# Reordering GpSimd's and TensorE's steps in a two-block convolution kernel: X1 ahead of the attention's product, the attention later and in the other bank, the masks' turn in step 1

**Trace summary.** How to read it: one execution, slowest core, us unless ns; L and a number is a source line. 1 busy time by engine, 2 the same in 40 slices (tenths; PEclk the granted TensorE clock), 3 DMA queues, 4 the chain that set the end, 5 groups by cost and what they waited for, 6 DMA issues and landing times.

```text
span 271.1 us, 6989 instructions
## 1 busy us (share of the span) xinstructions
PE 223.3 (82%) x2680; PEld 142.1 (52%) x2680; DVE 219.5 (81%) x517; ACT 187.1 (69%) x228; POOL 172.1 (63%) x248
## 2 busy tenths in 40 slices
PE   7769669698899888988998899889988996875640
PEld 3336335355566554755665566556655663644540
DVE  4797748998998999888989887897889788768182
ACT  4855539768787876697869786979697966533131
POOL 4357361626061718567777786868686859799872
PEclk9988979999999999999999999999999999997955
DMA  6999504100022502132125223422341233141224
GB/s 180 373 283 402 203 16 121 54 8 33 29 55 56 132 5 59 47 101 97 45 71 172 78 59 78 137 90 63 96 149 59 62 116 125 60 122 60 93 84 178
DMA packets 11975, 28.81 MB, mean 106 GB/s; under 512 B 2230, under 2 KB 3383, under 8 KB 11943
## 3 DMA queue, kind: packets, MB, share of 16 engines
q1 hardware_dynamic: 11797, 28.37, 32.4%
q10 hardware_dynamic: 146, 0.01, 0.0%
HBM read 21.76 MB, written 6.61 MB: 105 GB/s over the span
## 4 chain that ended last, share of the span: by engine, by line
POOL 29%; DVE 27%; PE 19%; issue 14%; ACT 5%; DMA 3%; SPq 1%; POOLq 0%; ACTq 0%; DVEq 0%
POOL X L442 7%; POOL o L437 7%; POOL o L424 7%; DVE bnst L653 7%; DVE RD L729 5%; DVE big L706 5%; PE big L969 5%; PE big L990 4%; DMA o<-in_w 3%; PE small L1028 3%; POOL r L416 2%; PE small L1041 2%; PE big L1060 2%; DVE gate L703 2%; DVE ve L682 1%
## 5 line engine op out<-in xcount | busy, mean ns | idle before, releaser
L990 PE MATMUL big<-S,w2t 64*64 64x392 f16 x1152 | 56.7, 338 | 7.0 <-DVE S L709 6.4
L969 PE MATMUL big<-E,w1t 64*128 64x392 f16 x576 | 55.4, 334 | 1.6 <-DVE w1t L804 1.5
L990 PEld LDWEIGHTS big<-S,w2t 64*64 64x64 f16 x1152 | 31.2, 108 | 28.2 <-DVE S L709 11.6
L558 ACT ACTIVATE round<-big 128x784 f16<-128x784 f32 x32 | 26.3, 820 | 22.8 <-PE big L990 22.8
L653 DVE BATCH_NORM_STATS2 bnst<-X 128x6 f32<-128x392 f32 x64 | 32.7, 553 | 9.6 <-POOL X L442 9.3
L424 POOL TENSOR_TENSOR o<-o,mask_b 128x784 f32<-128x784 f32 x15 | 27.9, 1860 | 18.4 <-ACT o L577 18.4
L1009 PE MATMUL big<-RD,wa 128*64 128x392 f16 x384 | 35.0, 331 | 5.6 <-issue 5.6
L969 PEld LDWEIGHTS big<-E,w1t 64*128 64x128 f16 x576 | 25.6, 95 | 24.3 <-issue 5.9
L1028 PE MATMUL small<-cs,o 128*112 128x130 f32 x224 | 33.6, 293 | 5.6 <-DVE o L749 3.8
L416 POOL TENSOR_TENSOR r<-ve,mhalf 128x1 f32<-128x1 f32 x16 | 9.8, 614 | 42.8 <-DVE ve L682 42.7
L1028 PEld LDWEIGHTS small<-cs,o 128*112 128x112 f32 x224 | 27.2, 181 | 14.5 <-issue 8.9
(11 more groups left out here) (131 smaller groups left out, 341.6 us busy)
## 6 DMA issues: line engine op xcount, KB each, us to landing
X<-in_x SPq DMA_DIRECT2D x16, 392.0 KB, 12.3
mask_b<-mask_rows SPq DMA_DIRECT2D x32, 196.0 KB, 3.5
out<-o SPq DMA_DIRECT2D x16, 392.0 KB, 2.4
att_b<-attention_rows SPq DMA_DIRECT2D x28, 196.0 KB, 3.9
o<-in_w SPq DMA_DIRECT2D x3, 576.0 KB, 7.6
o<-in_masks SPq DMA_DIRECT2D x1, 512.0 KB, 10.1
band<-in_band SPq DMA_DIRECT2D x1, 441.0 KB, 10.1
cs<-in_cst SPq DMA_DIRECT2D x1, 399.0 KB, 9.7
```

The lines of the kernel that those rows point to most:

```text
L969: mm = pe.matmul(acc[:, LOW + HALF * hh:LOW + HALF * (hh + 1)], w1t[64 * hh:64 * hh + 64, q, s, :], window(RH * hh, s // 3, s % 3, E[64 * ...
L990: mm = pe.matmul(acc[64 * q:64 * q + 64, LOW + HALF * r:LOW + HALF * (r + 1)], w2t[64 * r:64 * r + 64, s, 64 * q:64 * q + 64], window(RH * ...
```

**Starting point.**

| | us |
|---|---|
| median of the timed runs | 272.5 |
| the profiled execution's own time | 272.9 |
| span in its profile | 271.1 |
| TensorE matmuls busy | 223.3 (82%) |
| VectorE busy | 219.5 (81%) |
| ScalarE busy | 187.1 (69%) |
| GpSimd busy | 172.1 (63%) |
| VectorE idle ahead of statistics, ended by X1 of GpSimd | 9.3, in 9 waits |
| GpSimd idle ahead of the power for X1's variance, ended by VectorE | 42.7, in 14 waits |
| ScalarE idle ahead of the rounding of the second convolutions, ended by TensorE | 22.8, in 17 waits |

**Computes.**

```python
x = x + L0(_gn(x))      # X1, once this is done
x = x + L1(_gn(X1))     # the output

def L0(x):              # four parallel branches, each 64 channels -> 64 channels
    out = conv3x3(sign(tile(x, 4)), sign(w1), groups=4)       # the first convolutions
    out = relu(batchnorm1(out))
    out = conv3x3(sign(out), sign(w2), groups=4)              # the second convolutions
    out = batchnorm2(out) * lambdas                           # the mixing
    return relu(out.sum(over the four branches) + x)

def L1(x):
    m = resize(masks, 28 x 28 and 8 -> 32 images, bilinear)
    mid = x * m                                               # u
    atten = concat([mean_c(mid), max_c(mid), m])              # 3 planes per image
    atten = sigmoid(conv7x7(atten))                           # the attention
    out = mid * atten                                         # the attention's product
    rn = (out - mean_hw(out)) * rsqrt(var_hw(out) + eps) * gamma + beta
    return relu(5 * rn)
# _gn: group norm over pairs of channels, 32 groups per image
```

**Patch.** On GpSimd, X1 of tile k-1 comes ahead of the attention's product of tile k-5, and the scales of block two ahead of the last sum. On TensorE, the attention moves from ahead of the first turn to behind the first convolutions (`conv1(k + 1, 1)`), and from `small[0]` to `small[1]`; the waits of the turns, the group sums and the attention follow. ScalarE's sigmoid moves behind the rounding of the first convolutions, and its last relu works one tile further behind. The turn of the masks moves from the end of step 0 to the middle of step 1; the second mask resize uses the other bank and waits for one semaphore less. Nine matmuls without use are put around the join ahead of the loop, and the first weights lie in DRAM as two blocks, one after the other.

```diff
--- before.py
+++ after.py
@@ -295,7 +295,7 @@
             load_x(0)
             sp.dma_start(cs[:, 0:K_FIRST], cst[:, 0:K_FIRST]).then_inc(cst_in, 16)
             for q in range(2):
-                sp.dma_start(w1f[:, q, :], w1[:, q, :]).then_inc(w1_in[q], 16)
+                sp.dma_start(w1f[:, q, :], w1[q]).then_inc(w1_in[q], 16)
             sp.dma_start(w2f, w2).then_inc(w2_in, 16)
             load_x(1)
             sp.dma_start(cs[:, K_FIRST:K_N], cst[:, K_FIRST:K_N]).then_inc(cst_rest, 16)
@@ -480,10 +480,10 @@
             make_bias1(2)
             pool.wait_ge(cleared, CLEARED)
             for k in range(1, NT):
+                add_x(k - 1)
                 attend(k - 5)
-                add_x(k - 1)
+                scale3(k - 6)
                 last_sum(k - 7)
-                scale3(k - 6)
                 if k in BATCH_STEP:
                     power1(BATCH_STEP[k])
                     make_bias1(BATCH_STEP[k])
@@ -581,7 +581,7 @@
                 if has(t) and t % 2:
                     act.wait_ge(att_done, t // 2 + 1)
                     wait(act, att_stored, t // 2 * 16)
-                    act.activation(att_s[:, :], small[0][0:4 * NJ, AT_ATT:AT_ATT + CP], ACT.Sigmoid).then_inc(sigm, 1)
+                    act.activation(att_s[:, :], small[1][0:4 * NJ, AT_ATT:AT_ATT + CP], ACT.Sigmoid).then_inc(sigm, 1)
 
             def repeat_picks():
                 act.wait_ge(cst_rest, 16)
@@ -623,17 +623,18 @@
                 move_back(k, 0)
                 if has(k + 1):
                     round_sums1(k + 1, 0)
-                sigmoid(k - 3)
+                last_relu(k - 7)
                 round_sums2(k, 1)
                 move_back(k, 1)
                 if has(k + 1):
                     round_sums1(k + 1, 1)
+                sigmoid(k - 3)
                 sign_x(k + 2)
                 normalise2(k - 1)
                 pack_signs(k + 2)
-                last_relu(k - 6)
                 relu_block(k)
 
+            last_relu(9)
             sigmoid(13)
             last_relu(10)
             repeat_picks()
@@ -829,7 +830,7 @@
 
             def keep_mask_hw():
                 dve.wait_ge(mask_hw, 1)
-                ps = small[1][0:CP, 0:MB * NJ].rearrange("p (b j) -> p b j", j=NJ)
+                ps = small[0][0:CP, 0:MB * NJ].rearrange("p (b j) -> p b j", j=NJ)
                 dve.tensor_copy(mhw[:, 1:MB + 1, :], ps).then_inc(mask_hs, 1)
                 dve.tensor_copy(mhw[:, 0, :], ps[:, 0, :]).then_inc(mask_hs, 1)
                 dve.tensor_copy(mhw[:, MB + 1, :], ps[:, MB - 1, :]).then_inc(mask_hs, 1)
@@ -877,6 +878,8 @@
                 if k in BATCH_STEP:
                     terms1(BATCH_STEP[k])
                 stats_x1(k - 1)
+                if k == 1:
+                    keep_mask_rows()
                 reduce_chunks(k - 2, 0)
                 if has(k + 1):
                     gates(k + 1, 0)
@@ -890,8 +893,6 @@
                 if has(k + 1):
                     gates(k + 1, 1)
                 finish_block(k)
-                if k == 0:
-                    keep_mask_rows()
                 reduce_chunks(k - 2, 1)
                 reduce_chunks(k - 2, 2)
                 for t in X_STATS.get(k, ()):
@@ -925,6 +926,7 @@
                 wait(pe, var1, n)
                 if n >= 3:
                     wait(pe, pooled, 3 * (a - 4))
+                    wait(pe, sigm, (a - 4) // 2 - 1)
                 pe.matmul(group_at(0, z - a), cs[:, K_PAIR:K_PAIR + P],
                           mv[:, 0, a:z, :].rearrange("p t m -> p (t m)"), start=True, stop=True).then_inc(group1, 1)
 
@@ -933,7 +935,6 @@
                     return
                 pe.wait_ge(local[1], t + 1)
                 wait(pe, pooled, 3 * t - 4)
-                wait(pe, sigm, (t - 1) // 2)
                 pe.matmul(group_at(1), cs[:, K_PAIR:K_PAIR + P], mv[:, 1, t, :], start=True, stop=True)\
                   .then_inc(group2, 1)
 
@@ -1018,11 +1019,13 @@
                     pe.wait_ge(u_ready, t + 1)
                     wait(pe, var1, sum(k <= t + 2 for k in BATCH_STEP) + 3)
                     wait(pe, pooled, t * 3)
+                    if t == NT - 2:
+                        pe.wait_ge(sigm, t // 2)
                 elif n == 1:
                     wait(pe, var2, t + 1 if t == 14 else min(t + 2, NT))
-                    wait(pe, sigm, t // 2)
                 else:
                     pe.wait_ge(pooled, t * 3 + 1)
+                    wait(pe, sigm, t // 2)
                 for j in range(3 * n, min(3 * n + 3, NJ)):
                     at = (j - 3 * n) * (P + 2)
                     mm = pe.matmul(small[1 - n % 2][0:CP, at:at + P + 2], o[:, t, CP * j:CP * (j + 1)],
@@ -1032,13 +1035,14 @@
             def attention(t):
                 if not has(t) or t % 2 == 0:
                     return
-                pe.wait_ge(pooled, t * 3 + 3)
+                pe.wait_ge(pooled, t * 3 + (4 if t < NT - 3 else 3))
+                pe.wait_ge(var1, sum(k <= t + 3 for k in BATCH_STEP) + 3)
                 pe.wait_ge(mask_col, t + 1)
                 if t == 1:
                     pe.wait_ge(band_in, 16)
                 for m in range(9):
                     c, dj = m // 3, m % 3
-                    mm = pe.matmul(small[0][0:4 * NJ, AT_ATT:AT_ATT + CP],
+                    mm = pe.matmul(small[1][0:4 * NJ, AT_ATT:AT_ATT + CP],
                                    red[:, t // 2 % 2, c, dj:dj + NJ, :].rearrange("p j b -> p (j b)"),
                                    band[:, m * CH:(m + 1) * CH, :].rearrange("p k w -> p (k w)"),
                                    start=(m == 0), stop=(m == 8))
@@ -1073,9 +1077,8 @@
             def resize_mask_w():
                 pe.wait_ge(mask_hs, 1)
                 pe.wait_ge(cst_rest, 16)
-                pe.wait_ge(var1, 3)
                 for k in range(CH):
-                    mm = pe.matmul(small[1][0:CP, 0:MB * NJ], cs[:, K_RW + CP * k:K_RW + CP * (k + 1)],
+                    mm = pe.matmul(small[0][0:CP, 0:MB * NJ], cs[:, K_RW + CP * k:K_RW + CP * (k + 1)],
                                    mh[:, :, k:H:CH], start=(k == 0), stop=(k == CH - 1))
                 mm.then_inc(mask_hw, 1)
 
@@ -1130,7 +1133,9 @@
             sum_weights(False)
             sum_weights(True)
             fold_beta()
+            keep_clock(6, big[0][:, 512:BIG])
             join(1)
+            keep_clock(3, big[0][:, 512:BIG])
 
             for k in range(NT):
                 conv2(k, 0)
@@ -1141,7 +1146,8 @@
                 if k == 0:
                     resize_mask()
                     group_1(2)
-                attention(k - 3)
+                if k == 1:
+                    turn_mask()
                 turn(k - 2, 0)
                 conv2(k, 1)
                 if k == 1:
@@ -1151,10 +1157,9 @@
                     conv1(k + 1, 1)
                 if k == 0:
                     resize_mask_w()
+                attention(k - 3)
                 for hh in range(2):
                     mix(k, hh)
-                if k == 0:
-                    turn_mask()
                 turn(k - 2, 1)
                 turn(k - 2, 2)
                 join(k + 2)
@@ -1209,8 +1214,8 @@
     from concourse.bass_utils import run_bass_kernel_spmd
 
 
-    w1_l = np.asarray(L0_conv_w1).reshape(2, P, C, KS).transpose(2, 0, 3, 1).reshape(C, 2, KS * P)
-    w1_l = np.ascontiguousarray(np.concatenate([w1_l, w1_l]))
+    w1_l = np.asarray(L0_conv_w1).reshape(2, P, C, KS).transpose(0, 2, 3, 1).reshape(2, C, KS * P)
+    w1_l = np.ascontiguousarray(np.concatenate([w1_l, w1_l], axis=1))
 
     w2 = np.asarray(L0_conv_w2).reshape(2, 2, 64, C, 9)
     w2_l = np.ascontiguousarray(w2.transpose(1, 3, 4, 0, 2)).reshape(P, 2 * 9 * 64)
```

**Outcome.** New time over old: 0.9714, so faster.

The changed kernel took 267.78 us as a median of four runs (263.39, 265.76, 269.80 and 270.83), against 272.44 us before. The ratio is 0.9714, with a 95% interval of 0.9638 to 0.9789. So the change makes the kernel faster. In one job later the same kernel took 265.90 us (264.62 to 268.20) against 272.51.

The account below looks back on a forecast made before the run. The prediction took a ring alternating between GpSimd, VectorE and TensorE to hold the steady loop, with TensorE capping the gain. Its terms summed as 272.5 - 4 - 2 - 0.8 = 265.7 us, range 260.5 to 270.5.

Parts of the forecast that it names:

- its term: Steady loop: 0.4 us a step back, about 4 us over the ten steps that have the attention's product.
- The ring through GpSimd: Steady loop: X1 ahead of the attention's product shortens it about 1.8 us a step; VectorE gets back at most 0.99.
- The cap by TensorE: Steady loop: TensorE, busy 98.10 of 105.80 us over eight steps, caps the gain; some of its 7.7 us idle stays.
- the pause ahead of the mixing: Steady loop, TensorE: the attention behind the first convolutions fills this pause, as part of the about 4 us.
- the 2 us for the masks' turn: Start: TensorE no longer stands 3.50 us before the masks' turn in step 1; 2 us of it come back.
- The clock's term: Start: idle matmuls ahead of step 0 save part of the slow clock, 0.8 us.
- GpSimd as the limit: Start: GpSimd makes biases and X1 behind the mask mixing, so not all 4 us come back; 2 counted.
- the weights' layout: Start, weight load: the new layout moves the same bytes, so 0 us.
- The tail: From about 224 us: loses one ScalarE pass ahead of the last block's relu and keeps the rest.
- The way to the other side: Loop: sigmoid about 6 us later stalls GpSimd 2 us or more every second step; costs about 8 us, 274 us; slower 0.06.

**Why the prediction was right, and where it was wrong.**

**The main cause.** The kernel got faster because two moves together shortened the loop by 7.63 us, from 183.70 to 176.07 us between VectorE's block sums (its sum of mixing and residual) of tile 1 and tile 15. The start is what lies ahead of these two, the tail what lies behind; they gave 2.94 us and took 1.07. X1 ahead of the attention's product takes a GpSimd operation of 1.8 us out of the way of VectorE's statistics; GpSimd's new order alone gave 3.14 us, all in the steps without an attention (12.60 to 12.04 us). That order also puts the scales ahead of the last sum, which has no run of its own; that X1's place brings the gain is read from VectorE's waits for X1, which sank from 9.3 to 1.5 us. The attention behind the first convolutions, with the bank, the sigmoid and the waits that go with it, gave the other 4.5 us, in the steps with an attention (13.90 to 13.09 us). With GpSimd's order changed and ScalarE's last relu moved, but the attention in its old place, the loop took 180.58 us. With the attention moved and GpSimd's old order, it took 200.14 us.

**The direction and the total were right.** I had forecast 265.7 us with a range of 260.5 to 270.5; measured were 267.78 us, and 265.90 in a later job. The sum of the terms was 6.8 us; the two medians moved 4.7 and 6.6 us and the two profiles 9.5 and 7.1. That the total came so near is in part luck: the loop gave nearly twice its term, and the tail, for which I had no loss, took some back.

**The ring through GpSimd was right, but is less than half of the loop's gain.** The ring is GpSimd's u, product and X1, then VectorE's statistics. I said that X1 doesn't need the attention's product and that VectorE would get back at most its 0.99 us of waiting in a step. With the order alone its waits for X1 sank from 9.3 to 1.5 us. Where I failed is the size: I took 0.4 us a step over ten steps (the loop has eleven with a product), 4 us in all. Two steps went from 26.50 to 25.14 us, 0.68 a step, and the loop gave 7.6.

**The cap by TensorE was right for the end, wrong for what it left.** I read that TensorE was busy 13.34 of 13.40 us in a step with an attention and took that step for used up. Cut from one instruction to the same one a step later, that step had 13.17 us busy in 13.90. The 0.73 us of idle time were a wait for the signs that VectorE makes for the second convolutions, at 144.6 us, and my window ended at 144.70. The attention stood ahead of the second half of the second convolutions, and this made the wait: with GpSimd's new order alone ScalarE waited 2.17 us for these, VectorE 1.10 us for ScalarE, and TensorE 0.71 us for VectorE. In the new place the step is 13.09 us with 13.09 busy. I had said that the attention there fills the pause ahead of the mixing, as part of the 4 us. The place was right and the reason was not: a pause ahead of the mixing (0.82 us) stood only in steps without an attention, and the gain, more than half of the loop's, came from the second convolutions that no longer stand behind the attention.

**The start came to its size in one pair of profiles, but the 2 us for the masks' turn are not shown.** I counted 2 us for the masks' turn, ahead of which TensorE stood 3.50 us, and 0.8 for the clock. The profiles gave 2.94 us, and the wait of 3.50 us was gone. The clock's term holds: the first 36 matmuls of the second convolutions and the 18 of the first convolutions behind them, both in step 0, took together 3.71 to 3.72 us in all four profiles with the added matmuls, and 4.43 to 5.31 us in the four without. A part came back as another wait: the group sum of step 1 stands 2.68 us for the masks' rows, and 18 matmuls behind it took 2.96 us at the low clock instead of 1.70. I had named GpSimd as the limit that would give a part back, not this. Starts with the new program took 46.6 us in three profiles and 48.96 in one, starts with the old one 49.56, 48.96 and 49.00, but 46.17 in one. That shortest one still had its wait of 3.48 us ahead of the turn; what it lacked was the low clock behind it (its 36 matmuls took 1.72 us there, 2.52 in the kernel before). So the start of 2.94 us owes at least a part to where the low clock fell. The changed kernel with the old start took 267.89 us beside 265.90, which is inside the spread. That the weights' layout gives nothing was neither shown nor contradicted: ScalarE began to take their signs between 7.1 and 8.1 us with the old layout and between 7.5 and 7.9 with the new.

**The tail was wrong.** I said that it loses a ScalarE pass ahead of the last block's relu and keeps the rest. It grew by 1.07 us in one profile and by 3.5 in the other. GpSimd's new order alone already made it 38.88 us, against 37.84 before: X1 of the last tile ended 4.48 us behind the last block sum in the kernel before (236.77 + 0.97 - 233.26) and 6.29 with the new order alone (234.84 + 0.97 - 229.52). The cause is the scales ahead of the last sum. In the last step the last sum (L462) now stands between the variance of X1's normalisation (VectorE, L682) and its root (GpSimd, L416). The kernel before, then the one with GpSimd's new order alone:

```profile
232.20 0.22 DVE L682 SCALAR_TENSOR_TENSOR ve<-dm,veps 128x1 f32<-128x1 f32 x1
...
233.06 0.57 POOL L416 TENSOR_TENSOR r<-ve,mhalf 128x1 f32<-128x1 f32 x1
...
236.77 0.97 DVE L743 TENSOR_TENSOR X<-X,acc 128x784 f32<-128x784 f32 x1 [0.50 <-ACT acc L571]
```

```profile
228.46 0.22 DVE L682 SCALAR_TENSOR_TENSOR ve<-dm,veps 128x1 f32<-128x1 f32 x1
...
229.32 1.85 POOL L462 TENSOR_TENSOR o<-o,X 128x784 f32<-128x784 f32 x1
...
231.12 0.57 POOL L416 TENSOR_TENSOR r<-ve,mhalf 128x1 f32<-128x1 f32 x1
...
234.84 0.97 DVE L743 TENSOR_TENSOR X<-X,acc 128x784 f32<-128x784 f32 x1 [2.30 <-ACT acc L571]
```

From the variance to the root there were 0.64 us and now are 2.44. These 1.80 us are the delay of X1, since ScalarE normalises with that root ahead of the block's relu. The pass that ScalarE loses was real: in the whole change VectorE's addition for X1 begins 4.47 us behind the block sum instead of 5.32. But it then takes 1.87 us, so X1 ends 6.34 us behind (227.16 + 1.87 - 222.69):

```profile
226.37 1.84 POOL L424 TENSOR_TENSOR o<-o,mask_b 128x784 f32<-128x784 f32 x1 [1.01 <-ACT o L577]
...
227.16 1.87 DVE L744 TENSOR_TENSOR X<-X,acc 128x784 f32<-128x784 f32 x1 [1.45 <-ACT acc L571]
```

It begins while GpSimd works and ends 0.82 us after GpSimd's operation does. In the kernel before it began 0.13 us ahead of the end of GpSimd's and took 0.97 us. The Trainium skill, "SBUF — State Buffer", section "Who interferes with whom", says that a VectorE instruction with two SBUF inputs contends with a GpSimd instruction that reads SBUF. This trace agrees, with 1.87 us against 0.97. The spreading of the last attention over the channels, 32 matmuls, then added or took by the clock: 5.11 us before, 3.89 in the first profile of the changed kernel and 6.60 in the second.

**The way to the other side was real, but guarded.** I feared that the later sigmoid would make GpSimd stall for its reload, and put that at 274 us. In the changed kernel GpSimd waits 1.3 us in all for it. With GpSimd's old order the fear came true: 11.3 us of waits for the reload in 6 steps, 28.2 us of VectorE's waits for X1, and 288.73 us. I had let the stall act through u alone; in the old order X1 stands behind the product too, and it is that order which makes the stall dear: in one such step GpSimd waited 1.74 us for the reload, and VectorE then 3.37 us for X1.

**What stays open** is the distance between the profiles and the median. Runs of one program differ by up to 7.4 us (263.39 to 270.83), and their mean granted clock goes from 0.959 to 0.944. Profiles of one program show 2.4 us of it in the start, of which 1.6 are matmuls at the low clock in step 0, and 2.7 in the spreading, by the clock. The two runs at 269.80 and 270.83 us have no profile, so what else is in them isn't known. 27 more matmuls without use in the tail didn't narrow it: 266.82 us, over 3.9 us, with the spreading at the low clock still.

**What to carry to other kernels.**

When two engines' orders are changed together, look for the order that makes the other one safe: the later attention was worth 4.5 us with X1 ahead of the product, and with the product ahead the kernel was 16 us slower than the old one. In an engine with a fixed order, put first what another engine waits for and behind it what depends on a transfer. Look at the last step by itself: the same order that shortened the loop delayed X1 of the last tile by 1.8 us. And read a loop that alternates by each kind of step, from one instruction to the same one: a window cut elsewhere (13.34 busy of 13.40) hid the wait of 0.73 us in this step.

**What the runs showed of the hardware.**

The same 32 matmuls that spread the last attention took 3.83, 3.89, 4.05, 5.11, 6.60, 7.04, 7.13 and 7.13 us in eight profiles, and the same 36 matmuls in step 0 took 1.72 or 2.92 us with the same program. The granted clock over the spreading at 7.04 us was 0.51, the lower of its two levels (1.2 of 2.4 GHz), after TensorE had waited 2.51 us; but 6.60 us followed a wait of 1.28 and 3.89 one of 1.49, so the length of the wait alone doesn't tell which clock follows. The Trainium skill, "TensorE: Matmul & The Clock Gate", Part 1, says that how many matmuls run slow at a kernel's start varies from run to run of one kernel. These profiles agree, and show it in the tail too: 3.89 and 6.60 us in two profiles of one kernel. The loop itself, where the granted clock is 1.00, repeated within 0.2 us in all four profiles that have its order (176.06 to 176.22 us), so a loop's gain is read far more sharply from the traces than from the times.
